# Four of 202 chunks of a spline pass fetched row by row by Sync and ScalarE

**Trace summary.** How to read it: one execution, slowest core, us unless ns; L and a number is a source line. 1 busy time by engine, 2 the same in 40 slices (tenths; PEclk the granted TensorE clock), 3 DMA queues, 4 the chain that set the end, 5 groups by cost and what they waited for, 6 DMA issues and landing times.

```text
span 13799.2 us, 170261 instructions
## 1 busy us (share of the span) xinstructions
PE 8756.7 (63%) x40810; PEld 8310.4 (60%) x40811; DVE 6095.7 (44%) x11407; ACT 1100.9 (8%) x2838; POOL 10176.4 (74%) x9743
## 2 busy tenths in 40 slices
PE   2666655776776677767777777777777444444443
PEld 2565555666776577666666666666666444444443
DVE  3444444555555455555433333333333433333334
ACT  1222221000001000000000000000000000000000
POOL 5777774777775777775677777677777688888887
PEclk6555555555555555555555555555555555555555
DMA  4334432222222222221222222222222444444444
GB/s 91 76 76 80 88 82 45 52 54 52 51 51 47 47 52 57 55 53 38 57 54 54 54 54 52 58 54 54 54 54 55 65 72 70 70 72 71 70 72 72
DMA packets 950238, 839.86 MB, mean 61 GB/s; under 512 B 565539, under 2 KB 690033, under 8 KB 949611
## 3 DMA queue, kind: packets, MB, share of 16 engines
q0 software_dynamic: 492512, 430.94, 21.6%
q1 hardware_dynamic: 457611, 407.81, 11.0%
HBM read 762.49 MB, written 75.49 MB: 61 GB/s over the span
## 4 chain that ended last, share of the span: by engine, by line
POOL 63%; issue 23%; DMA 7%; PE 4%; DVE 2%; POOLq 0%; ACT 0%; DVEq 0%; ACTq 0%; SPq 0%
POOL ring L558 37%; POOL linN L558 12%; POOL sums L585 10%; DMA sums<-ring,idxb 7%; POOL hN L558 4%; PE acc L891 2%; PE acc L967 0%; PE acc L851 0%; POOL big L544 0%; DMA efs<-eft_dram 0%; POOLq L322 0%; PE acc L882 0%; DVE accS L1516 0%; DMA tab<-big 0%; PE acc L1033 0%
## 5 line engine op out<-in xcount | busy, mean ns | idle before, releaser
L558 POOL DMA_INDIRECT ring<-tabS,idxb x3232 | 3049.5, 944 | 1165.9 <-issue 984.4
L558 POOL DMA_INDIRECT ring<-tab,idxb x2496 | 2367.0, 948 | 1084.9 <-issue 759.9
L585 POOL DMA_INDIRECT sums<-ring,idxb x1616 | 2495.9, 1544 | 571.9 <-issue 456.6
L1373 DVE TENSOR_TENSOR hot<-sm,relC 128x1024 f32<-128x1024 f32 x1010 | 1236.3, 1224 | 3396.1 <-PE acc L906 2484.0
L902 PE MATMUL acc<-ring,hot 128*128 128x65 f32 x6464 | 1482.4, 421 | 1182.0 <-DMA ring<-tabS,idxb 1182.0
L902 PEld LDWEIGHTS acc<-ring,hot 128*128 128x128 f32 x6464 | 1408.5, 331 | 1256.2 <-issue 1256.2
L891 PEld LDWEIGHTS acc<-msg,hot 128*128 128x128 f32 x9696 | 1972.2, 318 | 175.2 <-issue 175.0
L891 PE MATMUL acc<-msg,hot 128*128 128x68 f32 (+1 forms) x9696 | 1994.5, 405 | 128.3 <-DVE msg L1503 114.3
L558 POOL DMA_INDIRECT linN<-tab,idxb x1776 | 1675.8, 944 | 541.4 <-issue 541.4
L1033 PE MATMUL acc<-dstN,hot 128*128 x3232 | 741.5, 424 | 1541.8 <-DVE hot L1367 1541.8
L967 PE MATMUL acc<-dstN,hot 128*128 x6464 | 1439.2, 423 | 422.8 <-DVE hot L1367 418.5
(11 more groups left out here) (269 smaller groups left out, 5903.7 us busy)
## 6 DMA issues: line engine op xcount, KB each, us to landing
relrow<-rel_d SPq DMA_DIRECT2D x808, 256.0 KB
ring<-keyR_d SPq DMA_DIRECT2D x202, 512.0 KB, 5.0
efs<-eft_dram SPq DMA_DIRECT2D x202, 256.0 KB
ring<-tabS,idxb POOLq DMA_INDIRECT x3232
ring<-tab,idxb POOLq DMA_INDIRECT x2496, 2.5
linN<-tab,idxb POOLq DMA_INDIRECT x1776
sums<-ring,idxb POOLq DMA_INDIRECT x1616, 3.2
idxb<-idx_d SPq DMA_DIRECT2D x1010, 4.0 KB, 1.8
```

Source lines behind the costliest of these rows:

```text
L558: pool.indirect_dma_start(slot(kind, j)[:, r, :], None, table, bass.IndirectOffsetOnAxis(ap=idxb[:, j, r:r + 1], axis=0)).then_inc(g_row[j ...
L585: pool.indirect_dma_start(sums_d[t], bass.IndirectOffsetOnAxis(ap=idxb[:, j, r:r + 1], axis=0), sums_out[:, j, r * D:(r + 1) * D], None, c ...
L1373: V.tensor_tensor(hot[:, j % 2, :].rearrange("p (s n) -> p s n", n=P), iotaS.unsqueeze(1).to_broadcast([P, CH, P]), relC[:, ds(k0, CH)].un ...
```

**Old kernel.**

| what | value |
|---|---|
| time, median of 3 | 13808.18 us (13801.08 to 13810.24) |
| profiled execution, its own time | 13801.08 us |
| its span in the trace | 13799.2 us |
| GpSimd busy, whole span | 10176.4 us (74%) |
| TensorE busy, whole span | 8756.7 us (63%) |
| Vector busy, whole span | 6095.7 us (44%) |
| ScalarE busy, whole span | 1100.9 us (8%) |
| 9200 to 9800 us, inside the second spline pass: GpSimd, TensorE, Vector busy | 453.41, 425.91, 226.71 us |
| the same stretch: granted TensorE clock, DMA share | 0.50, 0.25 |

**Computes.**

```python
def spline_conv(x, src, dst, u, W, lw, b):
    k = W.shape[0]                      # 2
    v = u[:, 0] * (k - 1)
    i0 = jnp.clip(jnp.floor(v), 0, k - 1).astype(jnp.int32)
    frac = v - i0.astype(v.dtype)
    i1 = jnp.minimum(i0 + 1, k - 1)
    Z = jnp.einsum('ni,kio->nko', x, W)
    msg = (1.0 - frac)[:, None] * Z[src, i0] + frac[:, None] * Z[src, i1]
    agg = jax.ops.segment_sum(msg, dst, num_segments=x.shape[0])
    cnt = jax.ops.segment_sum(jnp.ones_like(dst, dtype=x.dtype), dst, num_segments=x.shape[0])
    out = agg / jnp.maximum(cnt, 1.0)[:, None]
    return out + x @ lw + b

h = spline_conv(x, src, dst, edge_attr, W1, lw1, b1)
h = jax.nn.relu(h)
h = spline_conv(h, src, dst, edge_attr, W2, lw2, b2)
x = _layernorm(x + jax.nn.relu(h), axis=-1)
```

**Modification.** Of the 202 chunks of a spline pass, 198 stay with GpSimd and four go another way. They are taken in after GpSimd's chunk 96 and after its chunk 192, two at each place. For one of the two, Sync loads 1,024 indices into one partition, reads them four at a time into registers and issues one plain DMA of one table row for each, into a part of `accS`; ScalarE does the same for the other. Each starts its second chunk when TensorE has released its first. GpSimd's index tiles are no longer loaded by Sync one by one: the whole index table is loaded once into `penF`, and Vector copies 8 columns of it for each chunk, four chunks ahead.

```diff
--- before.py
+++ after.py
@@ -46,6 +46,11 @@
 ZW = 2 * (D + 1)
 USED = GB * AC
 HCH = SCH // 2
+SIDE = 2
+LEG = 96
+MAIN = CHUNKS - 2 * SIDE
+END = MAIN - SIDE * LEG
+assert LEG % 8 == 0 and 4 <= END <= 8 and END % 2 == 0
 assert LAST % 2 == 0 and GROUPS * GB == BLOCKS and GB * AC <= BANK
 
 
@@ -272,6 +277,10 @@
         b_free = sem("b_free")
         acc_rdy = sem("acc_rdy")
         acc_free = sem("acc_free")
+        i_all = sem("i_all")
+        i_col = sem("i_col")
+        s_idx = [sem(f"s_idx{e}") for e in range(2)]
+        s_row = [[sem(f"s_row{e}_{u}") for u in range(SIDE)] for e in range(2)]
         z_tab = sem("z_tab")
         w_tab = [sem(f"w_tab{t}") for t in range(TABLES)]
         i_perm = sem("i_perm")
@@ -329,6 +338,26 @@
 
             at = (2 * k + g % 2) * GD
             return home[:, at:at + GD]
+
+        idxA = penF[:, 0:STEPS].bitcast(i32)
+        side_z = [accS[:, e * CH * ZW:(e + 1) * CH * ZW] for e in range(2)]
+        efsF = efs[:, :, :, :].rearrange("p a s e -> p (a s e)")
+        side_i = [efsF[32 * e:32 * e + 1, 0:CH * P].bitcast(i32) for e in range(2)]
+
+        def side_at(e, u):
+
+            return MAIN + e * SIDE + u
+
+        def released(li, u, n):
+
+            return 2 + li * CHUNKS + u * (LEG + 2) + n
+
+        def row_indices(engine, e, at):
+
+            _, got = nc.values_load_multi_w_load_instructions(
+                side_i[e][0:1, ds(at, 4)], engines=[engine], min_val=0, max_val=BLOCKS * P - 1,
+                skip_runtime_bounds_check_because="node indices")
+            return got
 
         block = ctx.enter_context(nc.Block())
 
@@ -480,15 +509,25 @@
                         if m + lag < CHUNKS:
                             load_idx(m + lag, (j + lag) % use)
                 else:
-                    for n in range(use):
-                        load_idx(n, n)
+                    if li == 3:
+                        sp.dma_start(idxA, idx_d).then_inc(i_all, 16)
                     write_table()
                     n_ev.next(GROUPS)
-                    with sp.Fori(1, CHUNKS // use) as i:
-                        for j in range(use):
-                            load_idx(i * use + j, j)
-                    for m in range(CHUNKS // use * use, CHUNKS):
-                        load_idx(m, m % use)
+                    for u in range(SIDE):
+                        k = side_at(0, u) * CH
+                        with nc.allow_non_contiguous_dma(reason="one index per partition"):
+                            sp.dma_start(side_i[0].rearrange("o (s p) -> o s p", p=P),
+                                         idx_d[:, k:k + CH].rearrange("(o p) s -> o s p", o=1)).then_inc(s_idx[0], 16)
+                        sp.wait_ge(s_idx[0], 16 * (SIDE * (li - 3) + u + 1))
+                        if u:
+                            sp.wait_ge(b_free, released(li, u - 1, LEG + 1))
+                        else:
+                            sp.wait_ge(n_tab, 16 * GROUPS * (li + 1))
+                        with sp.Fori(0, CH) as c:
+                            for r in range(0, P, 4):
+                                for i, row in enumerate(row_indices(mybir.EngineType.SP, 0, c * P + r)):
+                                    sp.dma_start(side_z[0][r + i:r + i + 1, ds(c * ZW, ZW)],
+                                                 table[ds(row, 1), :]).then_inc(s_row[0][u], 16)
                 for name in ("r_dve", "r_act") if kind == "dot" else ("r_dve",) if kind == "ef" else ():
                     free[name].next(CHUNKS)
                 free["b_free"].next(CHUNKS)
@@ -546,7 +585,7 @@
                                             ).then_inc(s, 16)
             got = [Tally() for _ in range(SLOTS)]
             n_rows = Tally()
-            for (kind, heads), table in zip(PASSES, TABS):
+            for li, ((kind, heads), table) in enumerate(zip(PASSES, TABS)):
                 use = USE[kind]
 
                 def gather(slots):
@@ -559,10 +598,28 @@
                                                     bass.IndirectOffsetOnAxis(ap=idxb[:, j, r:r + 1], axis=0)
                                                     ).then_inc(g_row[j], 16)
 
+                def gather_all(u, n, j):
+
+                    pool.wait_ge(i_col, n + ((li - 3) * MAIN + u * LEG + 1))
+                    pool.wait_ge(b_free, n + (released(li, u, 0) - 3))
+                    hold(pool)
+                    for r in range(CH):
+                        pool.indirect_dma_start(slot(kind, j % use)[:, r, :], None, table,
+                                                bass.IndirectOffsetOnAxis(ap=idxb[:, j, r:r + 1], axis=0)
+                                                ).then_inc(g_row[j % use], 16)
+
                 pool.wait_ge(n_tab, n_rows.next(16 * GROUPS))
-                with loop(pool, CHUNKS // use, [(got[j], 16) for j in range(use)]):
-                    gather(range(use))
-                gather(range(CHUNKS % use))
+                if heads:
+                    with loop(pool, CHUNKS // use, [(got[j], 16) for j in range(use)]):
+                        gather(range(use))
+                    gather(range(CHUNKS % use))
+                else:
+                    for u in range(SIDE):
+                        with pool.Fori(0, LEG // 8) as i:
+                            for j in range(8):
+                                gather_all(u, i * 8 + j, j)
+                    for j in range(END):
+                        gather_all(SIDE, j, j)
 
             ready = Tally()
             added = [Tally() for _ in range(TABLES)]
@@ -711,6 +768,21 @@
                     for g in range(GROUPS):
                         rows_T(li == 4)
                     n_o.next(GROUPS)
+                    for u in range(SIDE):
+                        k = side_at(1, u) * CH
+                        with nc.allow_non_contiguous_dma(reason="one index per partition"):
+                            a.dma_start(side_i[1].rearrange("o (s p) -> o s p", p=P),
+                                        idx_d[:, k:k + CH].rearrange("(o p) s -> o s p", o=1)).then_inc(s_idx[1], 16)
+                        a.wait_ge(s_idx[1], 16 * (SIDE * (li - 3) + u + 1))
+                        if u:
+                            a.wait_ge(b_free, released(li, u - 1, LEG + 2))
+                        else:
+                            a.wait_ge(n_tab, 16 * GROUPS * (li + 1))
+                        with a.Fori(0, CH) as c:
+                            for r in range(0, P, 4):
+                                for i, row in enumerate(row_indices(mybir.EngineType.Activation, 1, c * P + r)):
+                                    a.dma_start(side_z[1][r + i:r + i + 1, ds(c * ZW, ZW)],
+                                                TABS[li][ds(row, 1), :]).then_inc(s_row[1][u], 16)
                 if heads:
                     pairs = -(-heads // 2)
                     nb = min(heads, 2)
@@ -892,12 +964,11 @@
                                    start=False, stop=False)
                 return ins
 
-            def add_rows(k0, j):
+            def add_rows(k0, j, z, landed, count):
 
                 at = offsets(k0)
-                z = slot("spline", j)
                 pe.wait_ge(hot_rdy, t_hot.next())
-                pe.wait_ge(g_row[j], rows[j].next(CH * 16))
+                pe.wait_ge(landed, count)
                 for r in range(CH):
                     T.matmul(accF[:, ds(at[r], D + 1)], hot[:, j % 2, r * P:(r + 1) * P], z[:, r, 0:D + 1],
                              start=False, stop=False)
@@ -1014,12 +1085,18 @@
                 else:
                     use = USE[kind]
                     open_acc()
-                    with loop(pe, CHUNKS // use, [(t_hot, use), (t_msg, use)] +
-                              [(rows[j], CH * 16) for j in range(use)]) as i:
-                        for j in range(use):
-                            add_rows((i * use + j) * CH, j)
-                    for j in range(CHUNKS % use):
-                        add_rows((CHUNKS // use * use + j) * CH, j)
+                    for u in range(SIDE):
+                        with loop(pe, LEG // use, [(t_hot, use), (t_msg, use)] +
+                                  [(rows[j], CH * 16) for j in range(use)]) as i:
+                            for j in range(use):
+                                add_rows((i * use + j) * CH + u * LEG * CH, j, slot("spline", j), g_row[j],
+                                         rows[j].next(CH * 16))
+                        for e in range(2):
+                            add_rows(side_at(e, u) * CH, e, side_z[e].rearrange("p (s w) -> p s w", w=ZW),
+                                     s_row[e][u], 16 * CH * P * (li - 2))
+                    for j in range(END):
+                        add_rows((SIDE * LEG + j) * CH, j % use, slot("spline", j % use), g_row[j % use],
+                                 rows[j % use].next(CH * 16))
                     close_acc()
 
```

(22 more changed lines are left out.)

**Outcome.** Slower: a run takes 11.7% more time than it did.

The changed kernel takes 15416.4 us (15410.78 to 15422.24) against 13809.01 us for the kernel before, measured together: a ratio of 1.1165, with a 95% interval of 1.1146 to 1.1185. The span of the profiled execution went from 13799.2 to 15416.3 us, 1617.1 us more.

What follows compares the result with a forecast made beforehand. The prediction took GpSimd's gathers to bound the spline passes, provided side chunks fit in 958 us. It summed 13808 - 80 (gathers saved) + 12 (later starts) = 13740 us, range 13720 to 14050.

Steps and rivals of the forecast that it cites:

- GpSimd sets the time, one gather per 1.247 us: In a spline pass GpSimd's gathers follow without a wait, 943 ns busy and 0.30 us of issue each; TensorE waits.
- the 79.8 us of the sum: Taking 32 gathers from each of two spline passes saves 64 x 1.247 = 79.8 us.
- Vector's index copies put off the start of a pass by 6 us: The first four copies come after the own-row additions: about 6 us back in each pass, 12 us in all.
- TensorE works off two fetched chunks within GpSimd's slots: TensorE needs about 7.5 us per fetched chunk, so it works off two while GpSimd fills its four slots.
- A row costs about 0.7 us, so a side chunk fits: Side chunk's 1,024 row fetches: 0.7 us a row, 730 us a chunk, within the 958 us of 96 GpSimd chunks.
- The gap between issues, 0.18 us: Between Sync's plain DMAs with a changing address: 0.18 us, or 1.00 us with one value load.
- The register load, 0.2 us a row: In the side chunks one load serves four rows, adding at most (1.00 - 0.18) / 4 = 0.2 us a row.
- The issue was taken at 333 ns: Sync issues a plain DMA with a changing address in 0.33 us; another form takes 0.63 us.
- The strongest way to the other side, a row too slow for the bound: Row takes 1.05 us, from two changing addresses or Sync-ScalarE sharing: 360 us more, 14100 us; chance of slower 0.30.
- GpSimd's four slots hide some 25 us of each wait: In the slow-row case the slots hide some 25 us, leaving TensorE about 90 us at each of four places.

**Why the prediction was wrong.**

**Main cause.** The change needs each side chunk of 1,024 rows within the 958 us that GpSimd takes for 96 chunks, 0.936 us a row. In their first chunks Sync takes 1.275 us a row and ScalarE 1.357 us, 1305 and 1389 us a chunk. At four places TensorE waits for `accS`, 1708.5 us in all, GpSimd stands still in turn (1680 us in all), and the kernel loses 1617.1 us. With half the rows fetched TensorE never waits for a side chunk, and the kernel takes 13727.39 us against 13791.49 before. A row is that slow because its 130 floats leave as 13 pieces: with 128 floats, 16 pieces, the same kernel takes 13726.47 us, and with 104 floats, 13 pieces again, 15410.39 us.

**GpSimd sets the time, one gather per 1.247 us: right.** 402 gathers in 500 us beside the row DMAs, as against 401 before. With half the rows fetched its work for a pass was 40.0 us shorter than before (2016.0 to 1976.0 us from first to last gather), so the 79.8 us of the sum were there in two passes.

**Vector's index copies put off the start of a pass by 6 us: right in kind and size.** With half the rows, from TensorE's closing of a pass to GpSimd's next gather it was 8630.11 - 8588.79 = 41.3 us, before it was 8658.67 - 8624.41 = 34.3 us: 7 us. The copies themselves take 174 ns and cost nothing visible.

**TensorE works off two fetched chunks within GpSimd's slots: right.** They took 6.83 us each when the rows were there.

**A row costs about 0.7 us, so a side chunk fits: wrong, and this step alone decided.** The sum had three terms. The gap between issues, 0.18 us, held roughly (0.99 - 0.785 = 0.2). The register load, 0.2 us a row, held as well: 0.72 to 0.77 us for four. The issue was taken at 333 ns, and took 784 to 787 ns (on ScalarE 1.27 us for the first behind each load). The 333 ns were read from DMAs that fill 128 partitions, while a row fills one. They were priced alike since both move with a changing address, but in form, partitions and pieces, they differ. Another form in the trace, the load of edge features at 0.63 us, was a warning that the price hangs on the form. It was passed over, although the sum with it, 1.0 us a row, already missed the bound.

**The strongest way to the other side, a row too slow for the bound, came true, with a wrong price and a wrong reason.** It named a row of 1.05 us from two changing addresses or from sharing, and 14100 us. With the source address fixed, and the register loads gone with it, the issue only fell from 784 to 746 ns. With ScalarE's DMAs left out it stayed at 784 ns, and Sync's row at 1.25 us. With ScalarE's measured 1389 us for a chunk the same sum gives 1389 - 985 = 404 us at each place, 13740 + 4 x 404 = 15356 us, still 60 below the measured time.

**GpSimd's four slots hide some 25 us of each wait: wrong, they hid 7 us.** TensorE waited 1708.5 us in all and GpSimd halted 1680 us. GpSimd's own wait counts the side chunks among those released, so it gathered only two chunks past each place before it stood, though its other two slots were free. These 18 us at each of four places are about what the sum above lacks.

**What the pieces do.** With 13 pieces, of 40 or of 32 bytes, the issue takes 784 ns and the next register load about 720 (ScalarE: 787 and 764). With 16 pieces of 32 bytes it is 529 and 300 ns. The Trainium skill (DMA: Bandwidth & Descriptors, "Why a DMA increments its semaphore by 16 and not by 1") says that a DMA of Sync or ScalarE runs on the largest number of engines up to sixteen that its form can be divided by, and that the issuer itself writes the increments missing to sixteen. By Perfetto Trace Analysis of the Trainium skill, "DMA Instruction — HWDGE (DVE, Sync)", these writes lie inside the time that the profile shows for the issue. The traces agree as far as they go: ScalarE's queue has 110,624 / 4,096 = 27 packets a row DMA with 13 pieces, 33 with 16 and 9 with 4, twice the pieces and one, and 16 pieces, tried in a row of 512 bytes, are the cheapest of the three. One equal price for each missing increment is ruled out: with 12 missing the issue took 622 ns, less than with 3 missing. That these writes are what makes the issue dear is argued, not shown. That the slow register load behind a DMA waits for them is a guess as well: it took about 720 ns on Sync with 3 missing and with 12.

**What to carry to other kernels.**

When a change moves work to an idle engine, give that engine's rate a bound from the stage it must hide behind, and price its instruction from one of the same form, partitions and pieces included. If the bound lies between the cheapest and the dearest price in the trace, the change is open, not likely. For many small DMAs from Sync or ScalarE, try a row length that splits into sixteen equal pieces: here 128 floats instead of 130 brought a row from 1.28 and 1.36 us to 0.88. That run left out a column that the result needs; a padded row, say of 144 floats, was not tried. And where an engine waits on one count for work of two kinds, see which slots the count really guards: here it held GpSimd back from two free ones.

**What was new about the hardware.**

- A plain DMA of one row in fewer than sixteen pieces slows down the issuer's next load from on-chip memory to its registers too, from 300 to about 720 to 770 ns. On ScalarE the first DMA behind a load then took longer as well: from its start to the next start 1.45 us, against 0.97 us for the two after it.
- Sync and ScalarE issue side by side almost freely: Sync's row took 1.275 us together and 1.248 us alone in the first chunk, 1.300 and 1.257 us in the last.
- Even with sixteen pieces the issue took 529 ns and not the 333 ns of DMAs over 128 partitions. The trace of the kernel before has 432 ns for such DMAs that follow each other at once, 331 ns for the first. What makes up the rest stays open.
- Every 128 rows, where the loop goes round, there is a pause: 4.3 to 4.9 us from one of Sync's row DMAs to the next in the first chunk, where behind a load it is 1.86 us otherwise, which makes some 20 us a chunk. In the first side chunk of the second pass the pauses were 6.6 to 7.2 us. On the page after, ScalarE's DMA queue and that of the instructions:

```profile
q10 hardware_dynamic: 110624, 2.36, 0.4%
q14 instruction: 446, 3.65, 0.1%
```

  The instruction queue had 95 packets before. With half the rows, and so half the code in the loop, it has 117, and the pauses are gone but for one at the start of each pass. With a fixed source row, which also makes the loop shorter, it has 119, and no step is above 3.5 us; with all rows in 16 pieces it has 446 again, and the pauses are there. That the pause is code being fetched is argued from this, not tested by itself.
